# Scores computed transposed, with the softmax turned by VectorE in 32x32 blocks

**Trace summary.** One profiled execution on the slowest core, in us unless ns is written; L12 is line 12 of the kernel. 1 busy time (PEld: TensorE's weight loads), 2 busy tenths in 40 slices (PEclk: granted clock), 3 DMA queues, 4 the chain that ended last, 5 costly groups with the idle time before them and its releaser, 6 DMA issues.

```text
span 1192.0 us, 16033 instructions
## 1 busy us (share of the span) xinstructions
PE 1166.8 (98%) x6336; PEld 969.6 (81%) x6336; DVE 667.9 (56%) x1110; ACT 445.9 (37%) x677; POOL 235.1 (20%) x87
## 2 busy tenths in 40 slices
PE   5899999999999999999999999999999999999998
PEld 4788888888888888888888888888888888888877
DVE  6755544554554545557665545545454554456884
ACT  4533433333343333335443333433333343334410
POOL 3530211212030121204252120211212030121010
PEclk9999999999999999999999999999999999999999
DMA  5510111102011111201351020110101001001023
GB/s 185 178 56 32 35 53 35 53 21 63 4 35 53 35 53 43 89 0 63 137 199 54 5 63 20 35 53 35 53 28 60 0 35 53 35 0 53 27 70 142
DMA packets 49830, 66.94 MB, mean 56 GB/s; under 512 B 4176, under 2 KB 22096, under 8 KB 49808
## 3 DMA queue, kind: packets, MB, share of 16 engines
q1 hardware_dynamic: 49728, 66.38, 16.8%
q0 software_dynamic: 80, 0.26, 0.1%
HBM read 60.34 MB, written 6.29 MB: 56 GB/s over the span
## 4 chain that ended last, share of the span: by engine, by line
PE 96%; DVE 3%; DMA 0%; ACT 0%; issue 0%; SPq 0%
PE ps L734 83%; PE ps L803 4%; PE ps L779 3%; PE ps L791 2%; PE ps L769 1%; PE ps L783 1%; PE ps L747 1%; DVE x_stage L574 1%; DMA x_stage<-x 0%; DVE xT_lo L528 0%; DVE mean L548 0%; DVE stats L545 0%; DVE o_lo L528 0%; DVE wq_stage L645 0%; DVE square L565 0%
## 5 line engine op out<-in xcount | busy, mean ns | idle before, releaser
L529 DVE SCALAR_TENSOR_TENSOR q_lo<-ps,bias_now,q_hi 128x512 fp32r<-128x512 f32 x128 | 96.1, 751 | 261.4 <-ACT q_hi L360 261.3
L734 PE MATMUL ps<-wo_hi,o_hi 128*128 128x512 f32 x512 | 211.4, 413 | 0.6 <-DVE o_lo L528 0.6
L734 PE MATMUL ps<-xT_hi,wq_hi 128*128 128x512 f32 x512 | 209.8, 410 | 1.3 <-issue 0.9
L734 PE MATMUL ps<-wo_hi,o_lo 128*128 128x512 f32 x512 | 210.1, 410 | 0.0
L734 PE MATMUL ps<-wo_lo,o_hi 128*128 128x512 f32 x512 | 209.9, 410 | 0.0
L734 PE MATMUL ps<-xT_lo,wq_hi 128*128 128x512 f32 x512 | 209.2, 409 | 0.0
L734 PE MATMUL ps<-xT_hi,wq_lo 128*128 128x512 f32 x512 | 208.6, 407 | 0.0
L360 ACT ACTIVATE q_hi<-ps,bias_now 128x512 fp32r<-128x512 f32 x128 | 88.2, 689 | 250.2 <-PE ps L734 250.1
L309 POOL TENSOR_TENSOR wo_lo<-wo_stage,wo_hi 128x2048 fp32r<-128x2048 f32 x16 | 73.9, 4616 | 528.4 <-ACT wo_hi L360 528.4
L734 PEld LDWEIGHTS ps<-xT_hi,wq_hi 128*128 128x128 f32 x512 | 96.1, 188 | 27.9 <-issue 2.0
L734 PEld LDWEIGHTS ps<-wo_hi,o_lo 128*128 128x128 f32 x512 | 96.0, 187 | 22.9
(11 more groups left out here) (91 smaller groups left out, 1716.3 us busy)
## 6 DMA issues: line engine op xcount, KB each, us to landing
wo_stage<-wo SPq DMA_DIRECT2D x16, 1024.0 KB, 5.2
wq_stage<-wq SPq DMA_DIRECT2D x15, 1024.0 KB, 5.7
wkv_stage<-wkv SPq DMA_DIRECT2D x32, 256.0 KB, 2.9
acc<-x SPq DMA_DIRECT2D x4, 1024.0 KB, 5.4
ctx_stage<-ctxT SPq DMA_DIRECT2D x12, 256.0 KB, 3.2
x_stage<-x SPq DMA_DIRECT2D x3, 1024.0 KB, 7.5
out<-acc SPq DMA_DIRECT2D x2, 1024.0 KB, 6.3
x_stage<-out SPq DMA_DIRECT2D x2, 1024.0 KB, 7.5
```

Source lines behind the costliest of these rows:

```text
L529: return nc.vector.scalar_tensor_tensor(out=o, in0=psum, scalar=bias, in1=f32(hi), op0=ALU.add, op1=ALU.subtract)
L734: mm = nc.tensor.matmul(o, a, b, start=(3 * n + i == 0), stop=(3 * n + i == last), skip_group_check=between is not None)
```

**Timings so far.**

| what | value |
|---|---|
| device time, median of 3 (lowest to highest) | 1198.75 us (1198.25 to 1198.75) |
| the profiled execution: its own time, its span | 1193.82 us, 1192.0 us |
| TensorE (PE) busy | 1166.8 us, 98% |
| VectorE (DVE) busy | 667.9 us, 56% |
| ScalarE (ACT) busy | 445.9 us, 37% |
| share of PE in the chain that ended last | 96% |
| granted TensorE clock | 0.999 |

**Reference program.**

```python
# x, ctx: (32, 64, 512); 32 query heads in 8 groups of 4, one key/value head per group, HDIM = 128
def xattn(query, kv):                                    # per batch: 64 queries, 64 keys
    q = (query @ Wq + bq).reshape(B, L, NKV, G, HDIM)
    k_, v_ = jnp.split(kv @ Wkv + bkv, 2, axis=-1)
    scores = jnp.einsum('blkgd,bmkd->bkglm', q, k) * scale
    attn = jax.nn.softmax(scores, axis=-1)
    o = jnp.einsum('bkglm,bmkd->blkgd', attn, v).reshape(B, L, NHEAD * HDIM)
    return o @ Wo + bo

x = x + xattn(layernorm(x), ctx)
x = x + jnp.einsum('bsh,oh->bso', layernorm(x), W * mask)
```

**Patch.** The scores are computed with keys on partitions: k is the stationary operand, in a tile where the 64 keys of a batch stand beside 64 zeroed columns, so that each batch writes its own half of the 128 rows and two batches accumulate in one group; the moving operand is the four heads' 256 query columns. There are 24 such matmuls in a step, in two blocks of 12 after v's projection, with v's transposes between. VectorE turns each half of the scores in 32x32 blocks, takes maxima of the 32 keys in a block, swaps them between neighbouring groups of 32 partitions with four copies, joins them, subtracts; the sums go the same way; then it scales the probabilities and turns them back. TensorE's transposes of the probabilities and ScalarE's copies of a score term are gone. GpSimd zeroes the key tiles once. PSUM banks are reassigned, and with them what each projection waits for; `proj_q` of the third head moves ahead of the attending.

```diff
-        k_parts = sb("k_parts", [P, GT // L, 2, L], F32R)
+        k_hi = sb("k_hi", [P, GT // L, P], F32R)
+        k_lo = sb("k_lo", [P, GT // L, P], F32R)
-        probs = sb("probs", [P, 2, 8, L])
+        probs = sb("probs", [P, 2, 16, 32])
+        probsT = sb("probsT", [P, 2, 512])
-        B_K, B_Q, B_O, B_VT, B_V = 2, [3, 4, 5, 2], [6, 7, 0, 1], 3, 4
-        S_BANKS, B_Y, B_T, B_X = [ps67, ps01], [5, 2, 3, 4], [6, 0], [7, 1, 5, 4]
+        B_K, B_Q, B_VT, B_V, B_S = 1, [2, 0, 3, 1], 2, 0, [3, 1]
+        B_O = B_Y = [6, 7, 4, 5]
+        B_TAIL_X = [1, 2, 0, 3]
...
+        def in_own_rows(k, b):
+            start = b * P - (b % 2) * L
+            return k[:, :, :].rearrange("p b m -> p (b m)")[:, start:start + P]
...
             def pT_hi_part(S, i):
-                act.wait_ge(pT_mm, S * 2 + (i + 1))
-                copy(pT_hi[:, :, i * P:(i + 1) * P],
-                     bank(B_T[i]).rearrange("p (t q) -> p t q", q=P)).then_inc(pT_hi_done, 1)
+                act.wait_ge(turned_back, S * 2 + (i + 1))
+                copy(pT_hi[:, 2 * i:2 * i + 2, :].rearrange("p c x -> p (c x)"), probsT[:, i, :]).then_inc(pT_hi_done, 1)
...
+            def half_blocks(rows, i):
+                return rows[:, 16 * i:16 * i + 16]
+            def spread(rows, i):
+                return half_blocks(rows, i).unsqueeze(2).broadcast_to([P, 16, 32])
+            def turn_scores(S, i):
                 n = S * 2 + (i + 1)
+                dve.wait_ge(s_mm, n)
+                nc.vector.transpose(probs[:, i, :, :].rearrange("p x m -> p (x m)"), bank(B_S[i])).then_inc(turned, 1)
+                dve.wait_ge(turned, n)
+                nc.vector.tensor_reduce(half_blocks(row_max, i), probs[:, i, :, :], AX_X, ALU.max).then_inc(max_done, 1)
+            def swap(far, own, done):
+                for e in range(4):
+                    f = e ^ 1
+                    nc.vector.tensor_copy(far[e * 32:(e + 1) * 32, :], own[f * 32:(f + 1) * 32, :]).then_inc(done, 1)
+            def shift(S):
+                dve.wait_ge(max_done, S * 2 + 2)
+                swap(far_max, row_max, max_swapped)
+                dve.wait_ge(max_swapped, S * 4 + 4)
+                nc.vector.tensor_tensor(full_max[:, :], row_max[:, :], far_max[:, :], ALU.max).then_inc(max_full, 1)
+                dve.wait_ge(max_full, S + 1)
+                for i in range(2):
+                    nc.vector.tensor_tensor(probs[:, i, :, :], probs[:, i, :, :], spread(full_max, i),
+                                            ALU.subtract).then_inc(shifted, 1)
+            def sums(S):
+                for i in range(2):
+                    dve.wait_ge(exp_done, S * 2 + (i + 1))
+                    nc.vector.tensor_reduce(half_blocks(row_sum, i), probs[:, i, :, :], AX_X, ALU.add).then_inc(sum_done, 1)
+            def inverses(S):
+                dve.wait_ge(sum_done, S * 2 + 2)
+                swap(far_sum, row_sum, sum_swapped)
+                dve.wait_ge(sum_swapped, S * 4 + 4)
+                nc.vector.tensor_tensor(full_sum[:, :], row_sum[:, :], far_sum[:, :], ALU.add).then_inc(sum_full, 1)
+                dve.wait_ge(sum_full, S + 1)
+                nc.vector.reciprocal(row_inv[:, :], full_sum[:, :]).then_inc(inv_done, 1)
+                dve.wait_ge(inv_done, S + 1)
+                for i in range(2):
+                    nc.vector.tensor_tensor(probs[:, i, :, :], probs[:, i, :, :], spread(row_inv, i),
+                                            ALU.mult).then_inc(scaled, 1)
+            def turn_probs(S, i):
                 n = S * 2 + (i + 1)
+                dve.wait_ge(scaled, n)
+                nc.vector.transpose(probsT[:, i, :], probs[:, i, :, :].rearrange("p x m -> p (x m)")).then_inc(turned_back, 1)
...
             def step(S, half, n, more=True, refill=None):
+                    turn_scores(S + 1, 0)
                     v_lo_part(S + 1)
+                    turn_scores(S + 1, 1)
+                    shift(S + 1)
...
+                y_sum(0)
+                if more:
+                    sums(S + 1)
+                y_sum(1)
+                if more:
+                    inverses(S + 1)
+                y_sum(2)
+                if more:
+                    turn_probs(S + 1, 0)
+                    turn_probs(S + 1, 1)
+                y_sum(3)
+                if more:
+                    pT_lo_part(S + 1, 0)
+                    pT_lo_part(S + 1, 1)
...
+            def scores(i):
+                for c in (2 * i, 2 * i + 1):
+                    o = bank(B_S[i])[:, (c % 2) * 256:(c % 2) * 256 + 256]
+                    terms = [(k, q, b) for b in (2 * c, 2 * c + 1) for k, q in ((k_hi, q_hi), (k_lo, q_hi), (k_hi, q_lo))]
+                    for t, (k, q, b) in enumerate(terms):
+                        mm = nc.tensor.matmul(o, in_own_rows(k, b), q[:, b, :, :].rearrange("p h l -> p (h l)"),
+                                              start=t == 0, stop=t == len(terms) - 1)
+                mm.then_inc(s_mm, 1)
...
             def step(S, G, half, n, more=True, refill=None):
-                    pe.wait_ge(y_left, S * NT + 2)
+                    pe.wait_ge(turned, S * 2 + 2)
                     proj_k(m)
-                    pe.wait_ge(y_left, S * NT + 4)
...
+                    pe.wait_ge(vT_done, S + 1)
                     proj_q(m, 0)
+                    pe.wait_ge(v_ready, S + 1)
                     proj_q(m, 1)
+                    proj_q(m, 2)
...
+                for r in range(2):
+                    pe.wait_ge(pT_ready, S * 2 + (r + 1))
+                    pe.wait_ge(y_left, S * NT + (2 * r + 2))
+                    attend(r)
                 if more:
-                    proj_q(m, 2)
                     pe.wait_ge(k_ready, S + 2)
-                    proj_q(m, 3, under_q(S + 1))
-                    proj_v(m, under_v(S + 1))
+                    proj_q(m, 3)
+                    pe.wait_ge(q_ready, S * GQ + (GQ + 1))
+                    proj_v(m)
+                    pe.wait_ge(q_ready, S * GQ + 2 * GQ)
+                    scores(0)
+                    turn_v(S + 1)
+                    scores(1)
...
-                    project_out(S + 1, under_y(S + 1), both_first=(refill == LAST_REFILL - 1))
+                project_out(S)
```

More of the change, by code:

```diff
@@ L104, in xattn_ffn @@
         o_lo = sb("o_lo", [P, NT, GQ, 2, L], F32R)
-        row_max = sb("row_max", [P, 16])
-        row_sum = sb("row_sum", [P, 16])
-        row_inv = sb("row_inv", [P, 16])
+        bias_stage = sb("bias_stage", [P, NB])
+        bias_now = sb("bias_now", [P, NB])
+        row_max, far_max, full_max, row_sum, far_sum, full_sum, row_inv = [
+            sb(n, [P, 32]) for n in ("row_max", "far_max", "full_max", "row_sum", "far_sum", "full_sum", "row_inv")]
         stats = sb("stats", [P, NT, 6])
@@ L110, in xattn_ffn @@
             sb(n, [P, NT]) for n in ("mean", "gap", "var", "root", "guess", "square", "rstd")]
-        ps01 = ctx.enter_context(nc.psum_tensor("ps01", [P, 2, 512], F32))
-        ps = [ctx.enter_context(nc.psum_tensor(f"ps{b}", [P, 512], F32)) for b in range(2, 6)]
-        ps67 = ctx.enter_context(nc.psum_tensor("ps67", [P, 2, 512], F32))
+        ps = [ctx.enter_context(nc.psum_tensor(f"ps{b}", [P, 512], F32)) for b in range(8)]
         def bank(b):
-            return ps01[:, b, :] if b < 2 else ps67[:, b - 6, :] if b >= 6 else ps[b - 2][:, :]
-        B_K, B_Q, B_O, B_VT, B_V = 2, [3, 4, 5, 2], [6, 7, 0, 1], 3, 4
-        S_BANKS, B_Y, B_T, B_X = [ps67, ps01], [5, 2, 3, 4], [6, 0], [7, 1, 5, 4]
-        B_END = [6, 0, 2, 3]
+            return ps[b][:, :]
+        B_K, B_Q, B_VT, B_V, B_S = 1, [2, 0, 3, 1], 2, 0, [3, 1]
+        B_O = B_Y = [6, 7, 4, 5]
+        B_TAIL_X = [1, 2, 0, 3]
         qkv_loaded, qkv_hi_done, qkv_ready = sem("qkv_loaded"), sem("qkv_hi_done"), sem("qkv_ready")
@@ L167, in f32, with own_keys, x_banks @@
             return ap.bitcast(F32)
-        def score_term(i, term):
-            return S_BANKS[i][:, :, :].rearrange("p i (x two m) -> p (i x) two m", two=2, m=L)[:, :, term, :]
+        def own_keys(k):
+            return k[:, :, 0:L]
+        def in_own_rows(k, b):
+            start = b * P - (b % 2) * L
+            return k[:, :, :].rearrange("p b m -> p (b m)")[:, start:start + P]
+        def x_banks(r):
+            return B_Y if r < 2 * HALVES else B_TAIL_X
         def acc_group(n):
@@ L424, in pT_hi_part, with o_hi_parts @@
             def pT_hi_part(S, i):
-                act.wait_ge(pT_mm, S * 2 + (i + 1))
-                copy(pT_hi[:, :, i * P:(i + 1) * P],
-                     bank(B_T[i]).rearrange("p (t q) -> p t q", q=P)).then_inc(pT_hi_done, 1)
+                act.wait_ge(turned_back, S * 2 + (i + 1))
+                copy(pT_hi[:, 2 * i:2 * i + 2, :].rearrange("p c x -> p (c x)"), probsT[:, i, :]).then_inc(pT_hi_done, 1)
+            def o_hi_parts(S):
+                for i in range(4):
+                    r, b = i // 2, i % 2
+                    act.wait_ge(o_mm, S * 4 + (i + 1))
```

(194 more changed lines are left out.)

65 lines of the change are left out of this document (20 added, 45 removed).

**After the run.** Change in run time: -3.8%.

The kernel after takes 1151.23 us (median of 4 runs, 1149.45 to 1153.8) against 1198.5 us before: a ratio of 0.962 (95% interval 0.9605 to 0.9632). The span of the profiled execution fell from 1192.0 to 1150.2 us; of the chain that ended last TensorE makes 88% and VectorE 8%.

The account below looks back on a forecast made before the run. TensorE, busy for 98% of the span, was taken as the bound: 4.9 us a step goes, 3.4 us comes, so 1.5 us a step and about 48 us over 32 steps. Expected 1150 us, range 1137 to 1164.

Parts of the forecast that it names:

- The bound and the place: TensorE's own time in a step decides; VectorE's new softmax work stays covered, its chain ending some 14 us after the scores.
- A turn of 128x512: VectorE, four in a step: each priced like another pass of that size, 0.69 us.
- The small copies: VectorE, eight in a step: put at 0.2 us, an estimate.
- VectorE's share: VectorE's busy share was to rise from 56% to about 70%, with four turns and eight small copies, less two adds.
- The transposes: TensorE's transposes of two halves of the probabilities, with the delay behind them: 0.9 us a step goes.
- The scores: TensorE: slipped-in scores and v's transposes cost 4.0 us a step; 24 new matmuls, shape changes and v's transposes 3.4 us.
- the gain of a step: TensorE in each step: 4.9 us goes and 3.4 us comes, so a step gains 1.5 us.
- a few us at the start and at the refills: Waits stay covered in the kernel except at its start and at the refills, where a few us were allowed.

**Why the prediction came out near the time, and where its steps missed.**

The kernel went from 1198.5 to 1151.23 us; 1150 us was forecast, partly by luck, as two errors offset each other. The main cause of the gain is that TensorE, busy for 98% of the time before, has less to do in each step: 32.37 us instead of 34.47. Three runs split the 2.1 us. With the transposes of the probabilities put back into the kernel after, a step took 0.97 us more and the kernel 1172.97 us. With the old 32 score matmuls in place of the 24 new ones, a step took 0.70 us more and the kernel 1166.52 us. With the two small bias tiles, which the change also moves, put back ahead of o, a step took 0.34 us more; the time of that kernel, 1154.92 us, does not show it, as its runs spread from 1148.14 to 1164.2. Together 2.0 us.

- **The bound and the place** were right: TensorE's own time decides, and the other engines' new work in a plain step stays covered; from 62 to 509 us TensorE's trace lists no wait. The margin was smaller than thought: in a plain step in which GpSimd works beside the softmax, the softmax chain ended 18.2 us after the scores (some 14 were forecast) and the attending began at 21.9. A turn of 128x512 takes 0.69 to 0.71 us, the price it was given. The small copies, put at 0.2 us, took 0.50 on average. VectorE's share rose to 72%; about 70% was forecast, though the prices given add up to some 66%.
- **The transposes**, priced at 0.9 us a step, cost 0.97.
- **The scores**: the exchange of 32 score matmuls for 24 was to save 0.6 us a step and saved 0.70, of which 0.60 lie in the blocks of the scores themselves (3.90 us with the old ones in the kernel after, 3.30 with the new). The 24 new ones with v's transposes were priced at 3.4 us. What moving 256 columns costs was read from the attending, 0.118 us, and held (0.119). The old 32 were short without being cheap: with them in the kernel after, sixteen took 1.70 us, 0.106 each, for 64 or 128 columns. Slipping them between large matmuls was not the cost: the kernel before with the same 32 in blocks took 1197.94 us, ratio 1.001. The Trainium skill, page "TensorE: Matmul & The Clock Gate", section "LDWEIGHTS (loading the stationary operand)", puts a load of the stationary operand at its columns divided by 1.2, in ns, whatever its rows. For 128 columns that is an estimate of about 107 ns; the pace of the short matmuls here, 0.106 us, agrees.
- **The step that failed first** was the gain of a step, put at 1.5 us: it took the large matmuls to keep their pace of 0.233 us. In the output projection they now start every 0.227 us, because o, their stationary operand, is shifted by 64 bytes since two small tiles were moved from ahead of it to behind it; wo, the moving one, lies where it did. With the tiles put back in the kernel after, the pace was 0.233 us again and a plain step 32.71 us. In the kernel before, the same move alone brought their pace to 0.228 us and the time from 1196.74 to 1193.32 us, 3.4 us. The prediction gave this move no term, and its 1.5 us a step were 2.1.
- **The step that failed second** was "a few us at the start and at the refills". The two refill steps, at the turn of the halves, lost 14.2 us, and the start 3.7. In the refill steps VectorE's small copies between partition groups and its joins of two SBUF tiles wait for GpSimd: a join of 128x32 elements took 4.38 us beside a GpSimd subtraction of 4.50 us, and 0.19 us elsewhere. TensorE waited 12.1 us there for the output sums behind them, and its clock fell after the idle time (granted clock 0.56 from 542 to 549 us). With GpSimd's work there cut to one column, the two steps took 69.1 us instead of 88.0 and the kernel 1132.29 us, 19 us less. The Trainium skill, page "SBUF — State Buffer", section "Who interferes with whom", has VectorE and GpSimd share a port pair that one instruction holds to its end, which copies and instructions with two SBUF inputs can need; the trace agrees, with those 4.38 us. In plain steps the same waits occur, 5.18 us for four copies, and cost nothing, as the softmax still ends 3.7 us before the attending. What the start lost was not tried: in the trace TensorE waits 2.2 us there for VectorE's first turn of the scores, ahead of k's projection.

So 1150 us against 1151.23 us comes of two errors that offset each other in the traces: 59 us from the plain steps where 48 were forecast for all steps, and some 18 us lost at the start and the refills where a few were allowed. The spans fell by 41.8 us and the times by 47.3; the other 5.5 us are a difference between executions.

**What to carry to other kernels.**

Where every matmul loads its own stationary operand, count matmuls before columns while they are short: 24 of 256 columns took 2.9 us and 32 of 64 and 128 took 3.4. When small VectorE work moves into SBUF, look at what GpSimd reads at that time and at what stands behind it in VectorE's order. When a diff also moves small tiles, price the shift of all that is allocated behind them.

**What the runs showed of the hardware.**

- 64 bytes in where the stationary operand of the output projection lies changed the pace of 512-column matmuls from 0.2275 to 0.233 us.
- A VectorE copy of 32x32 elements takes 0.17 us (the median of those of the sums is 175 ns), and up to 4.57 us beside GpSimd.
- After TensorE's idle time in the refill its clock fell, which adds to the loss: large matmuls behind that idle time start 0.43 us apart (at 545.09 and 545.52 us) where 0.227 is usual. A stretch of the kernel after right behind it (us, busy time and instructions of PE, PEld, DVE, ACT, POOL, then granted clock, DMA share, GB/s):

```profile
542.00:549.00 7.00, 6.33 (x20) 5.00 (x21) 5.29 (x9) 3.17 (x6) 0.00 (x0) 0.56 0.33 115
```

A granted clock of 0.56 on average means that most of this stretch ran at 1.2 GHz, the lower of the two levels; with GpSimd's work cut, the granted clock of the first refill step was 1.00.
